# Joined attention layers: one ring of four PSUM banks, scores issued three pairs ahead, the pieces in a new order

**Profiler page.** How to read it: one execution, slowest core, us unless ns; L and a number is a source line. 1 busy time by engine, 2 the same in 40 slices (tenths; PEclk the granted TensorE clock), 3 DMA queues, 4 the chain that set the end, 5 groups by cost and what they waited for, 6 DMA issues and landing times. The chain is left out here.

```text
span 1309.9 us, 20641 instructions
## 1 busy us (share of the span) xinstructions
PE 1165.3 (89%) x7388; PEld 897.3 (68%) x7388; DVE 831.0 (63%) x2027; ACT 634.9 (48%) x1420; POOL 678.7 (52%) x735
## 2 busy tenths in 40 slices
PE   5999999999999999999989669874788888899996
PEld 4788888888888888888878624433554556566664
DVE  6776666766757666667666456985554445566764
ACT  3655655555655555555652215103244444566663
POOL 3665665657655665566753032850136433456664
PEclk9999999999999999999999879997889999999999
DMA  6210221102211122102202000000010000000000
GB/s 204 65 49 17 65 65 52 58 21 65 66 49 39 44 65 65 48 18 65 65 17 80 17 0 1 1 0 1 22 43 26 2 1 1 1 2 10 2 10 17
DMA packets 35109, 47.04 MB, mean 36 GB/s; under 512 B 3865, under 2 KB 22082, under 8 KB 35010
## 3 DMA queue, kind: packets, MB, share of 16 engines
q1 hardware_dynamic: 34640, 44.83, 10.8%
q10 hardware_dynamic: 370, 0.91, 0.2%
HBM read 44.69 MB, written 1.05 MB: 35 GB/s over the span
## 5 line engine op out<-in xcount | busy, mean ns | idle before, releaser
L444 POOL TENSOR_TENSOR a_prob<-a_prob,a_inv_total 128x512 f32<-128x512 f32 x128 | 144.1, 1126 | 208.3 <-DVE a_inv_total L732 208.3
L1962 POOL TENSOR_TENSOR scores<-scores,neg_max 128x512 f32<-128x512 f32 x144 | 147.7, 1040 | 160.5 <-DVE neg_max L1833 160.5
L637 ACT ACTIVATE a_prob<-psum,a_neg_max 128x257 f32<-128x257 f32 x256 | 118.9, 472 | 94.1 <-DVE a_neg_max L729 93.3
L1758 ACT ACTIVATE prob_T<-psum 128x512 f32<-128x512 f32 x192 | 110.2, 591 | 75.7 <-PE psum L1677 75.2
L1677 PE MATMUL psum<-ident,scores 128*128 128x128 f32 x768 | 116.9, 285 | 9.8 <-POOL scores L1962 8.2
L1677 PEld LDWEIGHTS psum<-ident,scores 128*128 128x128 f32 x768 | 85.7, 144 | 47.3 <-issue 22.9
L1833 DVE CUSTOM_DVE_ANT_0 scores<-psum,ctx_rows 128x256 f32<-128x256 f32 x256 | 93.0, 419 | 25.6 <-PE psum L1661 25.4
L736 DVE TENSOR_TENSOR a_probT_lo<-psum,a_probT_hi 128x512 fp32r<-128x512 f32 x128 | 88.0, 687 | 32.6 <-ACT a_probT_hi L641 32.1
L566 PE MATMUL psum<-ident,a_prob 128*128 128x128 f32 x512 | 77.8, 274 | 24.0 <-DVE a_probT_lo L736 21.6
L566 PEld LDWEIGHTS psum<-ident,a_prob 128*128 128x128 f32 x512 | 60.0, 140 | 44.6 <-issue 20.8
L729 DVE TENSOR_REDUCE a_neg_max<-psum 128x2 f32<-128x514 f32 x128 | 87.2, 681 | 1.2 <-PE psum L486 1.2
(11 more groups left out here) (348 smaller groups left out, 3349.4 us busy)
## 6 DMA issues: line engine op xcount, KB each, us to landing
wk_raw<-in_L_xattn_wk SPq DMA_DIRECT2D x16, 512.0 KB, 6.5
wq_raw<-in_L_xattn_wq SPq DMA_DIRECT2D x16, 512.0 KB, 5.7
wv_raw<-in_L_xattn_wv SPq DMA_DIRECT2D x16, 512.0 KB, 3.7
wo_raw<-in_L_xattn_wo SPq DMA_DIRECT2D x16, 512.0 KB, 3.9
ctx_rows<-in_ctx SPq DMA_DIRECT2D x3, 512.0 KB, 4.4
x_rows<-in_x SPq DMA_DIRECT2D x2, 512.0 KB, 9.6
ctx_rows<-in_mask_Bx1xSxS_ff SPq DMA_DIRECT2D x1, 1024.0 KB, 5.6
out_dram<-x_rows SPq DMA_DIRECT2D x4, 256.0 KB, 2.1
```

The costliest lines, as they stand in the source:

```text
L444: pool.tensor_tensor(prob[:, m % 4, :, 0:S], prob[:, m % 4, :, 0:S], rtot[:, m % 4, :].unsqueeze(2).to_broadcast([P, 2, S]), ALU.mult)
L637: act.activation(prob[:, m % 4, q, 0:S + 1], s_bank(g)[:, q, 0:S + 1], ACT.Exp, bias=negm[:, m % 4, q:q + 1], accum_out=tot[:, m % 4, q:q ...
L1758: act.activation(pT[:, i % PT, :], t_bank(i), ACT.Exp, scale=1.0 if on_scalar(i) else -1.0).then_inc(exp_ok, 1)
L1962: pool.tensor_tensor(sc[:, i % SC, :, :], sc[:, i % SC, :, :], m[:, i % SC, :].unsqueeze(2).to_broadcast([P, 2, S]), ALU.subtract).then_in ...
```

**Starting point.**

| | us |
|---|---|
| time, median of 3 runs (lowest to highest) | 1309.61 (1308.8 to 1310.96) |
| the profiled execution, its own time | 1311.66 |
| its span | 1309.9 |
| PE / DVE / ACT / POOL busy over the span | 1165.3 / 831.0 / 634.9 / 678.7 |
| mean granted TensorE clock | 0.970 |

**Computes.**

```python
def _L2_xattn_ref(hidden_states, audio_kv, mask, Wq, Wk, Wv, Wo, ln_gamma, ln_beta, gate):
    a = _layer_norm(audio_kv, ln_gamma, ln_beta)
    Q, K, V = heads(hidden_states @ Wq.T), heads(a @ Wk.T), heads(a @ Wv.T)   # 16 heads of width 16
    scores = jnp.einsum('bhtd,bhsd->bhts', Q, K) * 16 ** -0.5
    attn = jax.nn.softmax(jnp.where(mask, scores, -jnp.inf), axis=-1)
    out = jnp.einsum('bhts,bhsd->bhtd', attn, V)
    return hidden_states + jnp.tanh(gate) * (merge(out) @ Wo.T)

def _L3_xattn_ref(hidden_state, enc, mask, Wq, bq, Wk, bk, Wv, bv, Wo, bo, gamma, beta):
    q, k, v = hidden_state @ Wq + bq, enc @ Wk + bk, enc @ Wv + bv   # 32 query heads, 8 key heads, width 8
    scores = jnp.einsum('bkgld,bksd->bkgls', q, k) / sqrt(8) + mask
    out = jnp.einsum('bkgls,bksd->bkgld', jax.nn.softmax(scores, axis=-1), v)
    x = merge(out) @ Wo + bo + hidden_state
    return (x - mean(x)) * rsqrt(var(x) + 1e-6) * gamma + beta
```

**Change tried.**

- Banks: a ring of banks 4 to 7 is shared by turns, sums and pieces in the order in which TensorE comes to them. Each use waits for the read of the use before it in the same bank.
- Scores go three pairs ahead of the turns; the number of buffers between copy out and turn stays six.
- The opening holds only what the first four and the next four heads need; the second chunk of keys, the other half of `x_T` and of the normed context come behind the first scores, the other stacks and the values behind the turns. The first scores of a group of four heads wait for the stacks of that group, not for all of the half. All stacks of the second half of the last layer are evicted by ScalarE.
- The factor of the first layer's queries is applied in the two evictions of Q instead of by a GpSimd instruction on the weight.
- GpSimd's extras (clearing and placing selection matrices, negating the mask, scale and offset of the final norm) are cut into smaller portions and set at other heads.
- Output pieces of the last layer have a step of three heads (the first batch two) instead of two.

```diff
@@ -1305,9 +1305,9 @@
 SMALL = {2: Small(16, 16, 16, 16 ** -0.5, 2), 3: Small(32, 8, 8, 1.0 / float(np.sqrt(np.float32(8.0))), 1)}
 BIG = 3e38
 N2, N3 = B * SMALL[2].H, B * SMALL[3].H
+LEAD = 3
 HEADS = N2 + N3
 QUADS = HEADS // 4
-F_BANK = 7
 
 
 def head_of(i):
@@ -1333,19 +1333,16 @@
     return [('OT', l, b, u, q) for q in range(SMALL[l].G // 4) for u in range(2)] + [('OB', l, b), ('OP', l, b)]
 
 
-def slot_pieces(l, h):
-    sh = SMALL[l]
-    return ([('Q', l, h, c) for c in range(NC)] + [('K', l, h, c) for c in range(sh.KC)] + [('V', l, h, n) for n in range(2 if l == 2 else 1)]
-            + [('SQ', l, h, g) for g in range(sh.G)] + [('SK', l, h, g) for g in range(8)])
+def stack_pieces(l, h, g):
+    return [('SQ', l, h, g), ('SK', l, h, g)] + ([('SK', l, h, 4 + g)] if l == 2 else [])
 
 
 def last_layers_orders():
 
 
-    opening = [('XT2', 0, c) for c in range(NC)] + [('CT', 0, c) for c in range(NC)] + [('Q', 2, 0, c) for c in range(NC)]
-    opening += [('XT2', 1, c) for c in range(NC)] + [('AT', 0, c) for c in range(NC)] + [('K', 2, 0, c) for c in range(NC)]
-    opening += [('SQ', 2, 0, g) for g in range(4)] + [('SK', 2, 0, g) for g in range(8)]
-    second = [('V', 2, 0, 0), ('V', 2, 0, 1), ('AT', 1, 0), ('AT', 1, 1)]
+    opening = [('XT2', 0, c) for c in range(NC)] + [('CT', 0, c) for c in range(NC)] + [('Q', 2, 0, 0)] + [('AT', 0, c) for c in range(NC)]
+    opening += [('Q', 2, 0, 1), ('K', 2, 0, 0)] + stack_pieces(2, 0, 0) + stack_pieces(2, 0, 1)
+    second = [('XT2', 1, 0), ('XT2', 1, 1), ('AT', 1, 0), ('AT', 1, 1), ('K', 2, 0, 1)]
     behind = {}
 
     def put(at, pieces, step=1):
@@ -1354,37 +1351,41 @@
             behind[at] = p
             at += step
 
-    put(0, [('CT', 1, c) for c in range(NC)] + [('Q', 2, 1, c) for c in range(NC)] + [('K', 2, 1, c) for c in range(NC)]
-        + [('SQ', 2, 1, g) for g in range(4)] + [('SK', 2, 1, g) for g in range(8)] + [('V', 2, 1, n) for n in range(2)])
-    put(20, output_pieces(2, 0) + [('XT3', 0), ('K', 3, 0, 0)])
-    put(28, [('SK', 3, 0, g) for g in range(7)])
-    put(35, output_pieces(2, 1) + [('XT3', 1), ('SK', 3, 0, 7)] + [('Q', 3, 0, c) for c in range(NC)]
-        + [('SQ', 3, 0, g) for g in range(8)] + [('V', 3, 0, 0)])
-    put(52, output_pieces(2, 2) + [('XT3', 2), ('K', 3, 1, 0)])
-    put(60, [('SK', 3, 1, g) for g in range(7)])
-    put(67, output_pieces(2, 3) + [('XT3', 3)])
-    put(73, [('SK', 3, 1, 7)] + [('Q', 3, 1, c) for c in range(NC)] + [('SQ', 3, 1, g) for g in range(8)] + [('V', 3, 1, 0)], 2)
-    put(99, output_pieces(3, 0), 2)
-    put(131, output_pieces(3, 1), 2)
-    put(163, output_pieces(3, 2), 2)
-    put(179, output_pieces(3, 3)[:2], 2)
+    put(0, stack_pieces(2, 0, 2) + [('V', 2, 0, 0), ('V', 2, 0, 1)] + stack_pieces(2, 0, 3))
+    put(8, [(kind, 2, 1, c) for kind in 'QK' for c in range(NC)] + [('CT', 1, 0), ('CT', 1, 1)] + stack_pieces(2, 1, 0) + stack_pieces(2, 1, 1))
+    put(20, output_pieces(2, 0) + [('XT3', 0)] + stack_pieces(2, 1, 2) + stack_pieces(2, 1, 3) + [('V', 2, 1, 0), ('V', 2, 1, 1)]
+        + [('K', 3, 0, 0), ('SK', 3, 0, 0), ('SK', 3, 0, 1)])
+    put(36, output_pieces(2, 1) + [('XT3', 1), ('Q', 3, 0, 0), ('Q', 3, 0, 1), ('SQ', 3, 0, 0), ('SQ', 3, 0, 1), ('V', 3, 0, 0)]
+        + stack_pieces(3, 0, 2) + stack_pieces(3, 0, 3)[:1])
+    put(51, output_pieces(2, 2) + [('XT3', 2)] + stack_pieces(3, 0, 3)[1:] + [p for g in range(4, 8) for p in stack_pieces(3, 0, g)])
+    put(67, output_pieces(2, 3) + [('XT3', 3), ('K', 3, 1, 0), ('Q', 3, 1, 0), ('Q', 3, 1, 1)]
+        + [(kind, 3, 1, g) for kind in ('SK', 'SQ') for g in range(8)] + [('V', 3, 1, 0)] + output_pieces(3, 0), 2)
+    put(133, output_pieces(3, 1), 3)
+    put(165, output_pieces(3, 2) + output_pieces(3, 3)[:2], 3)
     ending = output_pieces(3, 3)[2:]
 
-    bank = {p: k % 8 for k, p in enumerate(opening)}
-    bank.update(zip(second, (7, 6, 4, 5)))
-    bank.update({p: F_BANK for p in behind.values()})
-    bank.update(zip(ending, (7, 0, 1, 2)))
-
-    pe = [('F', p) for p in opening] + [('S', 0), ('S', 1)] + [('F', p) for p in second]
+    pe = [('F', p) for p in opening] + [('S', 0), ('S', 1)] + [('F', p) for p in second] + [('S', 2)]
     for i in range(HEADS):
         pe.append(('T', i))
         if i in behind:
             pe.append(('F', behind[i]))
-        if i % 2 and i // 2 + 2 < HEADS // 2:
-            pe.append(('S', i // 2 + 2))
+        if i % 2 and i // 2 + LEAD < HEADS // 2:
+            pe.append(('S', i // 2 + LEAD))
         if i % 4 == 1 and i > 4:
             pe.append(('A', i // 4 - 1))
     pe += [('A', QUADS - 1)] + [('F', p) for p in ending]
+
+
+    bank, earlier, held, ring = {}, {}, {}, 0
+    for kind, p in pe:
+        if kind != 'S':
+            if kind == 'F' and p in opening:
+                b = opening.index(p) % 8
+            else:
+                b = 4 + ring % 4
+                ring += 1
+            bank[kind, p], earlier[kind, p] = b, held.get(b)
+            held[b] = (kind, p)
 
     act, dve = [], [('statistics', 0), ('statistics', 1), ('normalise', 0)]
     maxima, at = 0, -1
...
@@ -1410,19 +1411,18 @@
             at = HEADS
             act.append(('keep', p))
         if kind == 'F':
-            if p == ('SQ', 2, 0, 0):
+            if p == ('V', 2, 0, 0):
                 act.append(('gate', 0))
-                dve.append(('mask', 0))
             if evictor(p) == 'act' or p[0] in 'QK':
                 act.append(('E', p))
             if evictor(p) == 'dve':
-                if p[0] == 'V' and p[1:3] == (2, 0):
-                    max_to(1 + p[3])
+                if p == ('K', 2, 0, 1):
+                    max_to(1)
                 elif at >= 0:
-                    max_to(at + 2)
+                    max_to(at + LEAD)
                 dve.append(('E', p))
-                if p == ('Q', 2, 0, 1):
-                    dve.append(('normalise', 1))
+                if p == ('Q', 2, 0, 0):
+                    dve += [('mask', 0), ('normalise', 1)]
                 if p[:2] == ('OP', 3):
                     dve.append(('moments', p[2]))
                     if at < HEADS:
...
+    return pe, act, dve, bank, earlier, behind
 
 
 def evictor(p):
     if p[0] in ('XT2', 'XT3', 'CT', 'AT', 'OB'):
         return 'act'
     if p[0] in ('SQ', 'SK'):
-        return 'act' if p[3] % 2 == 0 else 'dve'
+        return 'act' if p[3] % 2 == 0 or p[1:3] == (3, 1) else 'dve'
     return 'dve'
 
...
@@ -1568,13 +1566,21 @@
                     pe.wait_ge(ld[kind.lower() + str(l)], 16)
                     r = P if kind == 'Q' else SMALL[l].KR
                     for k in range(NC):
-                        mm = pe.matmul(ps[0:r, bank_of[p], :], weight(l, kind.lower())[:, k, c * P:c * P + r], src[:, k, :] if kind == 'Q' else src[:, k, hc(h)], start=k == 0, stop=k == NC - 1)
+                        mm = pe.matmul(ps[0:r, bank_of['F', p], :], weight(l, kind.lower())[:, k, c * P:c * P + r], src[:, k, :] if kind == 'Q' else src[:, k, hc(h)], start=k == 0, stop=k == NC - 1)
                     return mm
 
+                def bank_read(use):
+
+                    if earlier[use]:
+                        kind, what = earlier[use]
+                        if kind == 'F':
+                            landed(pe, [what])
+                        else:
+                            pe.wait_ge(exp_ok if kind == 'T' else kept, what + 1)
...
@@ -1647,10 +1654,11 @@
 
                     l, b, e = head_of(2 * s)
                     sh = SMALL[l]
-                    if s == 0:
-                        landed(pe, [p for p in number if number[p] < number['V', 2, 0, 0]])
-                    elif e == 0 and b % 2 == 0:
-                        landed(pe, slot_pieces(l, b // 2))
+                    if s < 2:
+                        pieces = [p for (kind, p), bank in bank_of.items() if kind == 'F' and bank < 4]
+                        landed(pe, [max((p for p in pieces if evictor(p) == who), key=number.get) for who in ('act', 'dve')])
+                    if e % 4 == 0 and b % 2 == 0:
+                        landed(pe, stack_pieces(l, b // 2, e // 4))
                     if s >= 2:
                         pe.wait_ge(s_read, 2 * s - 2)
                     at = b % 2 * S
@@ -1664,10 +1672,7 @@
                     mm.then_inc(s_full, 1)
 
                 def turn(i):
-                    if i < 2:
-                        landed(pe, [('AT', 1, i)])
-                    else:
-                        pe.wait_ge(exp_ok, i - 1)
+                    bank_read(('T', i))
                     if on_scalar(i):
...
@@ -1680,23 +1685,21 @@
                 def sums(n):
 
                     l, b, e = head_of(4 * n)
-                    if n == 0:
-                        pe.wait_ge(ones, 1)
-                        landed(pe, [('V', 2, 0, 0), ('V', 2, 0, 1)])
-                    else:
-                        pe.wait_ge(kept, n)
+                    bank_read(('A', n))
```

(103 more changed lines are left out.)

3 lines of the change are left out of this document (1 added, 2 removed).

**Outcome.** The edit saved 2.4% of the run time.

The changed kernel takes 1278.63 us (median of 4 runs, 1277.01 to 1278.83) against 1309.84 us before: a ratio of 0.9759, with a 95% interval of 0.9742 to 0.9776. That is 31.2 us less, where 19.5 us had been forecast. The profiled execution took 1278.61 us, with a span of 1276.7 us.

A forecast was written before the change was run, and what follows sets the result against it. The prediction took TensorE to set the pace of the joined stage, with only its short waits to fill: 4.5 + 8 + 5 + 2 = 19.5 us, from 1309.6 to about 1290 us, between 1279 and 1304.

The forecast's parts named there:

- TensorE sets the pace, and only idle time can be filled: Joined stage: TensorE is busy 36.85 of 40 us late; its work stays the same, so only its short waits can shrink.
- The clock: 2 us: Across the joined stage: some turns lose a small wait on a neighbouring piece and the clock is a little steadier, 2 us.
- The opening: 4.5 us: Opening, 6.7 us of waits: scaled weight no longer waited for, fewer stacks before first scores, 4.5 us off; turned context's wait stays.
- The middle: 8 us for the ring: Middle: with four banks in a ring, nearly all 9.0 us of stacks' waits for ScalarE's shared-bank eviction go, 8 us taken.
- The late part: 5 us: Late: of 7.0 us waiting for GpSimd's shifted scores, three pairs of lead and extras in portions save 5 us.
- The strongest way to the other side: Each of 48 groups gains a 0.3 us wait on VectorE's reads, 14 us; opening's gain returned; 1314 us; slower: chance 0.06.

**Why the prediction was right in its direction and too small in its size.**

The main cause of the gain is that four PSUM banks in a ring, instead of one, take the pieces (the transposes, projections, stacks, value and output blocks between the turns), so that a piece no longer waits for the eviction of the piece before it. With one bank for the pieces again the changed kernel took 1294.4 us instead of 1278.6 us; on the old order of pieces with two pairs of lead the ring took the kernel from 1305.1 to 1285.8 us. So the ring is worth 15.8 to 19.3 us. The same edit takes the turns from two banks to four and the sums from one to four. That part was not run alone, but before the change the turns waited for the exponential of an earlier head only once, for 0.7 us:

```profile
PE psum L1677 <- ACT prob_T L1758: 0.7, 1, 0.7
```

The second cause is the third pair of scores ahead: with two pairs the changed kernel took 1288.0 us, 9.4 us more, and on the old order the third pair was worth 14.2 us (1285.8 against 1271.6 us). The new order of the pieces gave nothing: with the old order, ring and three pairs the kernel took 1271.6 us, 7.1 us less.

**TensorE sets the pace, and only idle time can be filled.** Half right. TensorE was idle for 50.5 us of the joined stage before and for 32.8 us after. But its busy time for the same 2520 matmuls fell too, from 314.0 to 298.5 us, and that was not counted on. The 17.7 us of idle time look like the 17.5 us that the terms for waits had added up to, but that is luck: 4.5, 8 and 5 us were forecast for opening, middle and late part, and the idle time fell by 6.8 us up to the first weighted sums (one group of them for every four heads, 48 in all), by 13.5 us up to the 28th group, and rose by 2.6 us up to the last.

**The clock: 2 us.** This is the step that failed most. The missing share of the granted clock, times the length of the stretches up to the last sums, was 13.7 us before and 5.3 us after: by this estimate 8.4 us of the gain, where 2 us had been set down for the clock and the smallest waits together. Before, the clock stood at 0.91 and 0.88 in the two stretches of the opening and at 0.96 over the next 140.6 us; after, it was 1.00 in all of them until the late part of the kernel. The falls came behind clusters of short waits: the 16 matmuls of two value blocks behind the first scores, ahead of which TensorE had waited 2.0 us, took 6.06 us, and 1.99 + 1.89 us in the changed kernel. Putting VectorE's final norm two heads later shows the same at one spot: 2.9 us of idle time and 3.0 us of busy time went together, and no fall of the clock was left before the tail (the 14.4 us behind the last sums). A wait was priced at its own length when it cost up to twice that. Not every such cluster brings a fall: in the changed kernel waits of 1.26 and 1.83 us at 1179 and 1184 us brought none, and 0.61, 0.34 and 2.09 us at 1208 to 1212 us did. Of the 15.5 us of busy time some 7 us are not explained by the clock in the stretches; what they are stays open, since the ends of matmuls are modelled in the profile.

The Trainium skill, in "TensorE: Matmul & The Clock Gate", section "A second HAM failure mode: psum-queue depth-cycling", tells of a kernel that loses throughput because TensorE's short idle spells between groups make its clock swing between two levels. This trace agrees: the waits before the change were at most 2.3 us each behind the start of the stage, and the granted clock fell to 0.50, half of full speed (1.2 of 2.4 GHz), seven times before the tail.

**The opening: 4.5 us.** The waits for the scaled weight (2.3 us) and for the stacks went, and so did the wait for the turned context (1.3 us), which had been kept; up to the first sums the idle time fell by 6.8 us. The first scores came 10.7 us earlier after the stage's start (12.8 instead of 23.5 us). With the old order of pieces, ring and three pairs they came at 16.8 us, so 6.7 us of this are not the new order's. The 4.0 us that are its own, 6.8 us at the first sums, are work put off, not work saved: that old-order kernel was 6.7 us behind the changed one at the first sums, 1.4 us at the 24th group of sums, and ended 7.1 us ahead of it. With the final norm two heads later the new order took 1272.3 us; the old order took 1271.6 us without that. Removing the wait for the scaled weight is one of the smaller parts (banks, lead and order as before) that were worth 0 to 5 us together; which of them counts was not separated.

**The middle: 8 us for the ring.** The mechanism was right, the size too small. In the trace the stacks' waits of 9.0 us on the shared bank went, and 4.4 us of waits on the bank that the sums hold came in their place, and still the idle time from the first to the 28th group of sums fell by 13.5 us. On the old order with two pairs, the ring took 12.5 us of idle time (50.1 to 37.6 us) and 10.9 us of busy time (313.1 to 302.1 us) in the profiled executions, which lie 23.4 us apart; the medians lie 19.3 us apart. The forecast took the largest row of waits for the whole, left the many small waits for one and the same bank to a rounding term, and left the clock behind them out.

The Trainium skill, in "Perfetto Trace Analysis", section "Matmuls", says that independent groups of matmuls should rotate through different PSUM banks so that one group's eviction runs beside the next group's matmuls. The ring does this, and the runs agree, with 15.8 to 19.3 us.

**The late part: 5 us.** The waits for GpSimd's shifted scores fell from 7.0 to 0.7 us, as forecast, and yet the stretch from the 28th to the last group of sums grew from 98.4 to 105.1 us. For the lead alone the term was about right: the third pair shortened this stretch by 7.3 us in the new order (112.4 to 105.1 us) and by 5.9 us in the old one (100.1 to 94.2 us). What was overlooked is the new order, which lengthened it by 10.9 us with three pairs (94.2 to 105.1 us). First, it puts one value block and the six output pieces of a batch behind the 28th group: by the mean durations of the changed kernel 1.9 us, and 4 x 0.62 + 0.6 + 1.9 = 5.0 us, 6.9 us in all. Second, VectorE stands longer before the final norm of a batch, whose inverse deviation GpSimd has not made yet: 6.4 us in three waits, against 4.3 us before the change, and TensorE waits 8.4 us in five for the reads behind them. With the norm two heads later the kernel took 1272.3 us, and the late stretch 99.2 us. It is not the lead that brings VectorE's wait: it was 7.0 us with two pairs in the new order, and 3.4 us with three pairs in the old one. Nor is it that GpSimd makes the inverse one head later than before: with that and the old order, two pairs and the ring it was 4.3 us, as before the change. Why the new order lengthens it was not looked into.

**The strongest way to the other side.** It had each group of four heads gain a short wait on VectorE's reads. Such waits came, but six times, five of them around the output batches of the last layer, and not 48 times.

The shares do not add up exactly: the lead is worth 14.2 us on the old order and 9.4 us on the new one. Whether the third pair pays without the ring was not run, nor was the old order with the norm moved.

**What to carry to other kernels.**

Where the pace-setting engine runs a mixed stream of small jobs, let all its outputs share one ring of PSUM banks in the order of issue, and give the longest chain (here scores, read, shift, turn) one more step of lead. When you reorder work, look at every in-order helper that comes to a job which waits for someone else, and move that job back until its input is there. Work moved out of an opening pays only if it lands where TensorE idles; compare the two kernels at a late milestone, not at the first output.

**What the runs showed of the hardware that was not expected.**

Short waits went with falls of the granted clock to 0.50 for the work behind them: behind waits of 0.37 and 2.63 us, 16 matmuls of the sums took 1.94 us, and 1.84 us behind one of 1.52 us; elsewhere they took 1.07 us. Over the variants TensorE's busy time in this stage, for the same 2520 matmuls, lay between 295.3 us, with 29.0 us of idle time, and 314.0 us, with 50.5 us of idle time, and fell with the idle time. So in this stage an idle microsecond was paid for nearly twice. With VectorE's final norm two heads later no fall was left before the last sums, and the busy time was 295.6 us. Of the 18.4 us between that and 314.0 us the falls before the change account for 13.7 us, by the missing share of the clock times the length of the stretches; the rest stays open.
